# Another order of the prologue's transfers, and constant products on TensorE ahead of the first phase

## The diff under test

The first chunk of the context is now the sync engine's first transfer, and ScalarE issues the other chunks one at a time between its own steps, with the second half of the queries ahead of them and the weights behind. The order of the key work changes: GpSimd makes the low half of group g - 5 right behind the difference of group g, and the sync engine turns high and low halves in turn; the short loads that it issued between the transposes go behind them. Short steps move: the layer norm of the second query half and the reading of the mask go ahead of the reductions, the column roots and the gates' tanh into phase 0, the reduction of the mask's mark behind them. TensorE gets products of a constant tile with a zero tile: 11 before its first real product, 4, 2 and 2 between the products of the query, 2 behind each of the 26 pairs of score products, and 6 ahead of the first shift. Their results are not used.

```
+        AHEAD = 5
+        WARM = (11, 4, 6)
...
 def _(sp):
+            sp.dma_start(ctx_nat[:, lo:hi, :], cmain[:, lo:hi, :]).then_inc(sem("in_c0"), 16)
             sp.dma_start(wk0[:, :], a["L0_xattn_Wk"]).then_inc(sem("in_k0"), 16)
...
-            sp.dma_start(ctx_nat[:, lo:hi, :], cmain[:, lo:hi, :]).then_inc(sem("in_c0"), 16)
...
-            sp.dma_start(xres[:, 1], a["x"].rearrange("a (h p t) d -> (a h) p t d", p=128, t=QT)[1]).then_inc(sem("in_x1"), 16)
...
-            for g in range(4):
+            for g in range(AHEAD):
                 turn_keys(0, g)
-            for i, n in list(enumerate(WNAMES))[1:]:
-                sp.dma_start(wraw[:, i, :], a[n]).then_inc(sem("in_w"), 16)
-            sp.dma_start(gw[:, :], a["L1_ffn_gate_weight"]).then_inc(sem("in_w"), 16)
-            for g in range(4, 7):
+            for g in range(AHEAD, NG + 1):
+                turn_keys(1, g - AHEAD)
                 turn_keys(0, g)
+            for g in range(NG + 1 - AHEAD, NG + 1):
+                turn_keys(1, g)
             for n in COLS[2:]:
                 sp.dma_start(C[n], a[n].rearrange("(d o) -> d o", o=1)).then_inc(sem("in_v"), 16)
...
-            for g in range(7, NG + 1):
-                turn_keys(0, g)
-            for g in range(NG + 1):
-                turn_keys(1, g)
...
 def _(pool):
+            nc.gpsimd.memset(augw[:, :], 1.0 / 64.0)
+            nc.gpsimd.memset(aug[:, :], 0.0).then_inc(sem("warm"), 1)
...
+            for g in range(1, NG + 1):
+                diff(g)
+                if g == 6:
+                    inv_root(1)
+                if g >= AHEAD:
+                    diff_low(g - AHEAD)
+            for g in range(NG + 1 - AHEAD, NG + 1):
+                diff_low(g)
...
 def _(act):
+            act.dma_start(xres[:, 1], xv[1]).then_inc(sem("in_x1"), 16)
+            load(1)
+            act.wait_ge(sem("in_c0"), 16)
+            diff(0)
             full(0)
-            diff(0)
+            load(2)
             act.wait_ge(sem("m0_ps"), 1)
             nc.scalar.mul(m0[:, :], b7[:, 0:D + 2], SPLIT).then_inc(sem("m0"), 1)
+            diff(1)
             query0(0, 0)
-            diff(1)
             full(1)
+            load(3)
             query0(0, 1)
             for c in range(1, 7):
                 if c < 6:
                     full(c + 1)
                 diff(2 * c)
+                if c < 4:
+                    act.dma_start(wraw[:, 2 * c - 1, :], a[WNAMES[2 * c - 1]]).then_inc(sem("in_w"), 16)
+                    act.dma_start(wraw[:, 2 * c, :], a[WNAMES[2 * c]]).then_inc(sem("in_w"), 16)
+                elif c == 4:
+                    act.dma_start(wraw[:, 7, :], a[WNAMES[7]]).then_inc(sem("in_w"), 16)
+                    act.dma_start(gw[:, :], a["L1_ffn_gate_weight"]).then_inc(sem("in_w"), 16)
...
+                if c == 5:
+                    act.wait_ge(sem("nmr"), 1)
...
-            for c in range(7):
+            for c in range(3):
                 high(c)
...
             weights(0)
             weights(1)
             query0(1, 0)
+            high(3)
             query0(1, 1)
+            for c in range(4, 7):
+                high(c)
...
 def _(dve):
             stats(range(0, 8))
+            dve.wait_ge(sem("in_x1"), 16)
+            norm_a(1, xres[:, 1])
+            marks(0)
...
 def _(pe):
+            def busy(n, bank):
+
+                for _ in range(n):
+                    T.matmul(bank, augw[:, :], aug[:, :], start=True, stop=True, skip_group_check=True)
...
             def first_max(g, spare):
...
                     last.then_inc(sem("mf_ps"), 1)
+                    busy(2, spare)
...
+            pe.wait_ge(sem("warm"), 1)
+            busy(WARM[0], acc[:, 0, :])
...
+            busy(WARM[1], acc[:, 0, :])
             query0(0, 0)
+            busy(2, acc[:, 0, :])
             query0(0, 1)
+            busy(2, acc[:, 0, :])
...
             query0(1, 2)
+            pe.wait_ge(sem("any"), 1)
+            T.matmul(b6[:, 4:5], ones[:, :], small[:, 8:9], start=True, stop=True).then_inc(sem("any_ps"), 1)
+            pe.wait_ge(sem("w_out"), 2)
+            busy(WARM[2], acc[:, 0, :])
             pe.wait_ge(sem("dg"), 1)
```

More of the change, by code:

```diff
@@ L268, in _ @@
             cmain = cm[0:FULL * D, :].rearrange("(p t) d -> p t d", t=FULL)
+            lo, hi = CHUNKS[0]
+            sp.dma_start(ctx_nat[:, lo:hi, :], cmain[:, lo:hi, :]).then_inc(sem("in_c0"), 16)
             sp.dma_start(wk0[:, :], a["L0_xattn_Wk"]).then_inc(sem("in_k0"), 16)
@@ L271, in _ @@
             sp.dma_start(C[COLS[1]], a[COLS[1]].rearrange("(d o) -> d o", o=1)).then_inc(sem("in_bk"), 16)
-            lo, hi = CHUNKS[0]
-            sp.dma_start(ctx_nat[:, lo:hi, :], cmain[:, lo:hi, :]).then_inc(sem("in_c0"), 16)
             sp.wait_ge(sem("clr"), 1)
@@ L362, in _ @@
         def _(pool):
+            nc.gpsimd.memset(augw[:, :], 1.0 / 64.0)
+            nc.gpsimd.memset(aug[:, :], 0.0).then_inc(sem("warm"), 1)
             nc.gpsimd.memset(ctx_nat[:, FULL, :], 0.0)
             nc.gpsimd.memset(mask_i[:, FULL:NT], 0).then_inc(sem("clr"), 1)
-            nc.gpsimd.memset(augw[:, :], 1.0 / 64.0)
             nc.gpsimd.memset(neg1[:, :], -1.0).then_inc(sem("neg1"), 1)
@@ L395, in low_v, with diff @@
                                         ALU.subtract).then_inc(sem("v_lo"), 1)
-            for g in range(1, NG + 1):
+            def diff(g):
                 t0, n = span(g)
@@ L401, in _, with diff_low @@
                                         ALU.subtract).then_inc(sem("k_f"), 1)
[L402 to L405, removed]
+            def diff_low(g):
                 t0, n = span(g)
@@ L422, in column @@
                 lo, hi = COLUMNS[c]
-                if c:
-                    column_root(c)
+                column_root(c)
                 pool.wait_ge(sem("k_inv"), c + 1)
@@ L496, in _, with load @@
             cmain = a["ctx_1024"].rearrange("a k d -> (a k) d")[0:FULL * D, :].rearrange("(p t) d -> p t d", t=FULL)
-            for c, (lo, hi) in list(enumerate(CHUNKS))[1:]:
+            def load(c):
+                lo, hi = CHUNKS[c]
                 act.dma_start(ctx_nat[:, lo:hi, :], cmain[:, lo:hi, :]).then_inc(sem(f"in_c{c}"), 16)
@@ L556, in _ @@
                 diff(2 * c)
+                if c < 4:
[4 more added lines that the diff above has]
+                    act.dma_start(gw[:, :], a["L1_ffn_gate_weight"]).then_inc(sem("in_w"), 16)
                 if 2 * c < NG:
                     diff(2 * c + 1)
-            for c in range(7):
-                high(c)
[L561 to L566, removed]
+                if c == 5:
+                    act.wait_ge(sem("nmr"), 1)
+                    for q in range(QT):
+                        last = nc.scalar.activation(nrm[:, q, :], xres[:, 1, q, :], ACT.Identity, scale=lnrs[:, 1, q:q + 1],
+                                                    bias=nmr[:, q:q + 1])
+                    last.then_inc(sem("n0"), 1)
+            for c in range(3):
+                high(c)
             weights(0)
@@ L677, in main @@
                         prep_rows(rows_due(i))
+                        if i == 20:
+                            act.wait_ge(sem("in_v"), 16 * len(COLS))
+                            nc.scalar.activation(tg[:, :], gates[:, :], ACT.Tanh).then_inc(sem("tg"), 1)
                         if i == 46:
@@ L796, in marks @@
                     dve.wait_ge(sem("any_ps"), 1)
-                    V.tensor_scalar(small[:, 9:10], b7[:, 4:5], 1.0, None, ALU.min).then_inc(sem("any_sb"), 1)
+                    V.tensor_scalar(small[:, 9:10], b6[:, 4:5], 1.0, None, ALU.min).then_inc(sem("any_sb"), 1)
                     dve.wait_ge(sem("any_sb"), 1)
@@ L826, in _ @@
                     query0(0, 1)
[L827 to L834, removed]
+                elif g == 5:
                     dve.wait_ge(sem("ln_inv"), 2)
@@ L920, in main @@
                             query0(1, 1)
+                            marks(1)
                             marks(2)
@@ L1225, in query0, with first_max @@
                     last.then_inc(sem("c0"), 1)
-            def first_max(g):
+            def first_max(g, spare):
                 n = 512 if g < NG else TAILW
@@ L1246, in _ @@
             T.matmul(b7[:, D + 1:D + 2], wraw[:, 0, :], C["L0_xattn_bk"], start=True, stop=True).then_inc(sem("m0_ps"), 1)
+            busy(WARM[1], acc[:, 0, :])
             query0(0, 0)
+            busy(2, acc[:, 0, :])
             query0(0, 1)
+            busy(2, acc[:, 0, :])
             for g in range(NG + 1):
-                first_max(g)
+                first_max(g, acc[:, 0, :] if g < 9 else b7[:, :] if g < 12 else b6[:, :])
                 if g == 1:
                     query0(0, 2)
[L1253 to L1256, removed]
                 elif g in (8, 9):
@@ L1259, in _ @@
                 elif g in (10, 11):
-                    pe.wait_ge(sem("any_sb"), 1)
+                    pe.wait_ge(sem("q_lo"), 1)
```

(1 more changed line is left out.)

## The computation

```
x: 1024 x 128 queries      ctx: 6404 x 128 keys and values, a mask over keys
h0 = attention(x Wq + bq, ctx Wk + bk, ctx Wv + bv)      # softmax over 6404 keys
x  = x + tanh(g) * h0 ;  x = x + tanh(g) * ffn0(x)       # ffn0: one gated cell
h1 = attention over layernorm(ctx), masked, then a layer norm
x  = x + tanh(g) * h1 ;  out = x + tanh(g) * moe(x)      # 32 experts, top 6
```

## Baseline

| what | us |
|---|---|
| median of 3 runs (lowest, highest) | 525.69 (525.41, 526.46) |
| the profiled execution's own time | 523.44 |
| its span in the trace | 521.6 |
| TensorE busy in the span | 466.8 (89%) |
| VectorE, ScalarE, GpSimd busy | 399.7, 361.6, 212.9 |
| TensorE busy from 0 to 66 us | 41.89 |
| VectorE busy from 0 to 66 us | 46.08 |

### Its profile

How to read it: one execution, slowest core, us unless ns; L and a number is a source line. 1 busy time by engine, 2 the same in 40 slices (tenths; PEclk the granted TensorE clock), 3 DMA queues, 4 the chain that set the end, 5 groups by cost and what they waited for, 6 DMA issues and landing times.

```text
span 521.6 us, 10964 instructions
## 1 busy us (share of the span) xinstructions
PE 466.8 (89%) x4281; PEld 300.6 (58%) x4281; DVE 399.7 (77%) x875; ACT 361.6 (69%) x657; POOL 212.9 (41%) x202
## 2 busy tenths in 40 slices
PE   2857799999989999999999999899899879679996
PEld 1313466666666765566676556576577645346664
DVE  3599699988776759966797998688855586997764
ACT  2863389999877765568999567878799835265553
POOL 3944889899621135510102552011000044256554
PEclk9978899999999999999999999999999997999999
DMA  8435412223247000002100000000099000049700
GB/s 296 101 56 91 100 31 42 42 46 58 42 97 148 1 1 1 1 1 72 35 1 1 1 1 2 1 1 1 13 195 220 11 1 2 1 96 204 156 1 21
DMA packets 48452, 28.60 MB, mean 55 GB/s; under 512 B 35757, under 2 KB 41361, under 8 KB 48145
## 3 DMA queue, kind: packets, MB, share of 16 engines
q1 hardware_dynamic: 47536, 24.76, 22.8%
q10 hardware_dynamic: 864, 3.15, 1.7%
HBM read 20.43 MB, written 0.79 MB: 41 GB/s over the span
## 4 chain that ended last, share of the span: by engine, by line
PE 57%; DVE 21%; ACT 6%; POOL 5%; DMA 4%; SPq 3%; issue 3%; POOLq 0%; DVEq 0%; ACTq 0%
PE acc L1338 6%; PE acc L1340 6%; PE acc L1339 6%; PE bk L1269 6%; PE sco L1304 6%; PE sco L1306 6%; PE sco L1305 6%; DVE p_lo L860 5%; DVE mx L864 3%; DMA c_key<-p_lo 3%; POOL h_key L400 2%; ACT p_hi L643 2%; PE sco L1486 2%; PE sco L1487 2%; PE sco L1488 2%
## 5 line engine op out<-in xcount | busy, mean ns | idle before, releaser
L860 DVE TENSOR_TENSOR p_lo<-p_f,p_hi 128x512 f16<-128x512 f32 x141 | 101.2, 732 | 42.9 <-ACT p_f L644 37.5
L864 DVE TENSOR_REDUCE mx<-bk 128x1 f32<-128x512 f32 (+1 forms) x156 | 97.1, 661 | 14.0 <-PE bk L1269 13.7
L445 POOL TENSOR_TENSOR p_lo<-p_f,p_hi 128x512 f16<-128x512 f32 x63 | 76.0, 1210 | 52.3 <-ACT p_f L644 52.2
L481 POOL TENSOR_TENSOR p_lo<-p_f,p_hi 128x512 f16<-128x512 f32 x42 | 48.9, 1165 | 107.2 <-ACT p_hi L703 107.2
L643 ACT ACTIVATE p_hi<-sco 128x512 f16<-128x512 f32 (+1 forms) x102 | 60.8, 596 | 44.0 <-PE sco L1306 32.8
L643 ACT ACTIVATE p_hi<-sco,ck 128x512 f16<-128x512 f32 (+1 forms) x102 | 70.5, 691 | 26.1 <-PE sco L1306 23.7
L1338 PE MATMUL acc<-h_val,p_hi 128*128 128x128 f16 (+1 forms) x408 | 73.6, 219 | 7.6 <-DVE p_lo L860 5.1
L1338 PE MATMUL acc<-c_val,p_hi 128*128 128x129 f16 (+1 forms) x408 | 74.6, 219 | 3.3 <-DVE p_lo L860 1.8
L1339 PE MATMUL acc<-c_val,p_hi 128*128 128x128 f16 (+1 forms) x408 | 74.5, 220 | 0.0
L1340 PE MATMUL acc<-c_val,p_lo 128*128 128x129 f16 (+1 forms) x408 | 74.4, 219 | 0.0
L1339 PE MATMUL acc<-h_val,p_hi 128*128 128x128 f16 (+1 forms) x408 | 73.5, 219 | 0.0
(11 more groups left out here) (292 smaller groups left out, 1169.8 us busy)
## 6 DMA issues: line engine op xcount, KB each, us to landing
ctx_nat<-in_ctx_dram ACTq DMA_DIRECT2D x2, 1024.0 KB, 9.1
ctx_nat<-cw_rows SPq DMA_DIRECT2D x2, 1024.0 KB, 14.1
h_val<-cw_rows SPq DMA_DIRECT2D x2, 1024.0 KB, 14.0
ctx_nat<-cw_rows SPq DMA_DIRECT2D x2, 512.0 KB, 6.4
c_val<-cw_rows SPq DMA_DIRECT2D x2, 512.0 KB, 18.3
h_val<-cw_rows SPq DMA_DIRECT2D x2, 512.0 KB, 6.5
h_key<-cw_rows SPq DMA_DIRECT2D x2, 512.0 KB, 19.4
c_val<-cw_rows SPq DMA_DIRECT2D x4, 192.0 KB, 17.1
```

The costliest lines, as they stand in the source:

```text
L445: nc.gpsimd.tensor_tensor(p_lo[:, c % GRP, :], p_f[:, c % GRP, :], p_hi[:, c % GRP, :], ALU.subtract).then_inc(sem("p_low_pool"), 1)
L481: nc.gpsimd.tensor_tensor(p_lo[:, s, :], p_f[:, s, :], p_hi[:, s, :], ALU.subtract).then_inc(sem("hid_lo"), 1)
L860: V.tensor_tensor(p_lo[0:n, s, :], p_f[0:n, s, :], p_hi[0:n, s, :], ALU.subtract).then_inc(sem("p_low"), 1)
L864: V.reduce_max(mx[:, j, g:g + 1], bank[:, 0:n], axis=AX.X).then_inc(sem("mx"), 1)
```

## Forecast, written ahead of the run

Key chain and VectorE's reductions bound the stretch before phase 0. Shift 8.4 us sooner, 5.00 us wait gone, about 2.5 us of shift and exponentials added: 525.7 - 10.8 = 514.9, predicted 515.0 us, range 511.5 to 519.0.

## On the chip

New time over old: 0.9912, so faster.

| | before | after |
|---|---|---|
| median of 20 executions each (lowest, highest), us | 524.26 (521.69, 526.46) | 521.91 (514.80, 524.08) |
| profiled execution's own time, us | 523.44 | 522.83 |
| its span in the trace, us | 521.6 | 520.7 |

The ratio after to before is 0.9912, with a 95% interval of 0.9886 to 0.9938. The change is faster by half a per cent to one per cent, where 2% were forecast, and its executions lie 9.3 us apart, those of before 4.8.

What follows compares the result with a forecast made beforehand.

Steps and rivals of the forecast that it cites:

- which chain would end last: Ahead of phase 0: last key near 45 us instead of 61.35, so VectorE's chain ends last, its shift near 48.
- the reductions then run 29.3 us back to back: VectorE's 26 score-pair reductions: no 3.9 us of idling before them and no layer norm (about 1.4 us) between them.
- should start near 12.7: Start of q_lo, 15.46 us before, expected near 12.7 because ScalarE gets to the first query sooner.
- 6.5 to 7 were said: Landing of the first context chunk, issued first: 6.5 to 7 us instead of 10.34.
- GpSimd's key work ends at 40 to 42 us: GpSimd's differences, low halves and short pieces: some 30 us of work from about 8.5 us, d_lo ending near 40 to 42.
- from q_lo to the end of the shift, 35.5 us: VectorE's stretch from q_lo through the reductions to the shift's end: about 35.5 us instead of 41.1.
- the lead lasts: From the first phase on, TensorE nearly saturated: the start about 10.8 us sooner was expected to last to the end.
- the extra products should fit under the reductions: TensorE's added constant products behind the score pairs: expected to fit under VectorE's reductions of 1.18 us a pair.
- The feared slow pace: TensorE staying at 0.40 us a product: 26 pairs cost 41.2 instead of 29.3 us, time about 527; chance of slower 0.04.

## Review

### Why the prediction missed: the order worked, and one small VectorE instruction gave most of it back

The forecast was 515.0 us (511.5 to 519.0), 10.8 us less than the 525.7 of the three runs known then; the median after is 521.91, against 524.26 in the same set. The main cause of the miss is one small VectorE instruction in the middle of the reductions, which GpSimd's new unbroken row held for up to 6.27 us; a late start of the reductions is the second.

- **Right: which chain would end last.** The forecast said that alternating the high and low halves of the keys would take the last key off the end. It did: VectorE stood idle 5.00 us for it before and not at all after. With the constant products left out and only the order of transfers and work changed the kernel took 521.02 us, so the order is what gained.
- **Wrong, and the main cause: "the reductions then run 29.3 us back to back".** The reductions themselves cost 29.1 us, as said. But between the sixth group and the seventh VectorE makes one product on 128 x 4 elements from two SBUF tensors, a term that the forecast put at nothing. Before, it fell where GpSimd waited for a transfer and took 0.15 us. The new order closes GpSimd's gaps: it works without a break from 17.5 to 38.2 us, and in the first of two profiled executions the product was held for 6.27 us, to the end of that row. Moved to GpSimd, it took the median to 517.30 us; left on VectorE, with GpSimd paused there, it took 0.15 us and the median was 517.55. The two agree, and both lie 3.2 to 4.6 us below the changed kernel's two medians, 521.91 and, beside other kernels on another occasion, 520.79. All eight of their executions took at most 518.2 us, which 7 of the changed kernel's 30 did. The same move with the constant products left out on both sides took the median from 521.02 to 517.31 us (ratios to before 0.9924 and 0.9868, with intervals that do not overlap).
- **Wrong: q_lo "should start near 12.7" us.** It is the low half of the first queries, behind which the reductions start. It started at 16.54 and 15.84 in the two profiled executions, later than the 15.46 of before. The first chunk landed even sooner than forecast (ScalarE begins on it at 5.28 us; 6.5 to 7 were said), but the two bias columns now stood behind its 512 KB in the same queue: the second lands 6.6 us after its issue instead of 3.6, and TensorE's first real product starts at 9.05 instead of 5.52. ScalarE, in order, waits for that product, and GpSimd for ScalarE: 5.75 us idle from 8.9 to 14.7. With the bias columns put first, on top of the moved product, q_lo came at 14.37 us and the median was 515.98; the weight behind the chunk then held TensorE to 8.33.
- **Wrong: GpSimd's key work ends at 40 to 42 us.** It ended at 49.0. GpSimd's work was sized rightly at some 30 us, but its waits were left out: 6.1 us for ScalarE at the start and 5.2 us for transposed keys near the end. This was not on the chain that ended last.
- **Right in size, once the hold was short: from q_lo to the end of the shift, 35.5 us.** In the execution of the changed kernel that was held for only 0.75 us, q_lo began at 15.84 and the shift ended at 51.11: 35.3 us. In the one held for 6.27 us it was 39.2. That is 3.9 us more and not 5.5, because the shift itself took 1.7 us there, beside an idle GpSimd, instead of 4.2; but TensorE was busy with the second half's queries and with constant products until 58.0 us, 2.3 us behind the shift, so that VectorE stood idle 4.65 us behind it instead of 2.52, and phase 0 began 6.8 us later than in the other execution.
- **Partly right: the lead lasts.** In the first of the two profiled executions, phase 0 began 0.98 us sooner and the span was 0.9 us shorter. In the other, phase 0 both began and ended 7.75 us sooner, and the span was 5.7 us shorter; 1.6 of the 2 us went right behind phase 0, where TensorE's mean granted clock was 0.57 to 0.58 from 144 to 148 us, against 1.00 at the same place before. What lowered it there is not shown.
- **Right, for another reason: "the extra products should fit under the reductions".** The feared slow pace did not come: in the held execution most pairs of score products took 0.59 us. But the products bring nothing that the medians show: with the 4-column product on GpSimd the kernel took 517.30 us with them and 517.31 without. They do end the reductions 2.9 us sooner, but the shift then runs into GpSimd's next subtractions and takes 2.65 us for what takes 0.87 alone, so it ends at the same 51.4 us.

The part that the forecast left out is VectorE held by GpSimd. The trace of before showed it already: in the shift, a product of two 4-column SBUF tensors took 1.08 us beside GpSimd's subtractions, and 0.16 us in the changed kernel beside an idle GpSimd. VectorE's timeline, before and then after:

```profile
52.54 1.08 DVE L961 TENSOR_TENSOR small<-cq,small 128x4 f32<-128x4 f32 x1
```

```profile
54.47 0.16 DVE L985 TENSOR_TENSOR small<-cq,small 128x4 f32<-128x4 f32 x1
```

The Trainium skill's page "SBUF — State Buffer", in "Who interferes with whom", says that a VectorE instruction with two SBUF inputs contends with a GpSimd instruction that reads SBUF. The Trainium skill says on the same page, in "SBUF: two separate sides", that of two such instructions the one that starts first keeps the shared pair of ports for its whole instruction while the other blocks fully. The traces agree that it blocks (6.27 us against 0.15). Read as a wait of at most one instruction, the second sentence differs from the traces: the hold outlasted five borders between GpSimd instructions, and here the measurement decides. The reductions, which read from PSUM, ran beside the same row at 1.18 us a piece, before and after.

What is still open is what lets VectorE through at a border. In the two executions of the same code it came 0.51 and 0.53 us after the start of a GpSimd subtraction, and was held for six instructions in one and for one in the other. That the spread of the changed kernel's times, 514.8 to 524.1 us, comes from this is likely but not shown for each; with the product moved or GpSimd paused, four times each lay within 4.0 and 1.9 us, so some spread stays without that hold.

### What to carry to other kernels

When a change fills an engine's gaps, list what used to run in those gaps: a two-input VectorE instruction of 0.15 us took up to 6 us once GpSimd's row beside it had no hole. Move such small work to the engine that runs the row, or leave a pause where it comes by. And before a large transfer is put first, look at who waits for the small ones that then stand behind it, through every engine that runs in order: a column of 0.5 KB kept three engines waiting.

### What the runs showed of the hardware that was not expected

- A VectorE instruction waiting for GpSimd was not served at the next border between GpSimd instructions: it waited 6.27 us across five borders in one execution and 4.45 us in a kernel without the constant products, each time until GpSimd fell idle for 0.77 and 0.94 us; in another execution it got in at the first border, after 0.75 us. The profile counts such waiting as busy time, with no releaser: it is found by comparing an instruction's duration with its size (6273 ns for 128 x 4 elements).
- TensorE's clock followed the hole. In the five microseconds from 35 to 40, where VectorE was held and TensorE mostly idle (0.49 us busy), its mean granted clock was 0.61, and the score products behind the hole took 1.01 us a pair at 39.51 us against 0.59 at 43.78. In the execution held for only 0.75 us TensorE was busy for 4.74 of the same five microseconds, at a clock of 1.00.
